# Where TensorE transposes the first quantised tile of a pair: between the halves of a later product, or ahead of both

## The chip, the core and the metric

One core of one Trainium2 chip runs the kernel. The metric is the device time of one execution in microseconds (us); the time before is the median of three runs. Five engines work beside each other, each through its own instructions in order, and meet at semaphores: TensorE (PE: matmuls and transposes), VectorE (DVE), ScalarE (ACT), GpSimd (POOL) and SyncE (SP, which only starts transfers here).

## The reference, cut to what matters

2048 tokens of 512 numbers pass two stages: a gated feed-forward whose weights are chosen by the token's id (an expert mixture), and then a quantised feed-forward ("BitLinear"). The change lies in the second, of which this is the core:

```
xq = act_quant(rms_norm(layer_norm(x)));  z = xq @ wq1.T + b1        # 512 -> 2048
h  = gelu(silu(z));   n = layer_norm(h) * ln_g + ln_b                # over 2048
s  = 127 / max|rms_norm(n)| per token;  q2 = clip(round(rms_norm(n) * s)) / s
out = x + q2 @ wq2.T + b2                                           # 2048 -> 512
```

## The kernel before, in words

The 2048 tokens lie in 16 tiles of 128. A first part sorts the tokens by expert, runs the expert feed-forward, quantises the rows that feed the second feed-forward and rounds its weights. Then a loop over 8 pairs of tiles, A = 2n and B = 2n + 1, does what is shown above. There is no planner: each engine has its order written out by hand, and semaphores count finished tiles. In the loop the following steps matter; the line of the instruction stands behind each.

- **z(t,0)** and **z(t,1)**, the two halves of the first product of tile t (`first_half`, L1118 and L1123): each is eight matmuls of 512 columns and two small ones that add the bias, into two of the four PSUM banks 0 to 3. There is one set of these banks, so z(t,h) waits until ACT's silu has read the same half of tile t-1 (`act_ok`).
- ACT: the silu of the two halves (L547), the gelu of the tile (L599), the sum of squares for the variance (L605), and later the sum of squares of the normed rows (L612).
- DVE: negative mean and centring (L960, L965), scale and shift (L972), largest magnitude (L976), four small ones for the scale of the quantisation (L981 to L988).
- POOL: two small powers (L454, L460), the quantisation to integers, **q2(t)** (L464), and the scattered store of a finished tile (L468).
- **T(t)**, 16 transposes of q2(t) on TensorE (`transpose_q2`, L1186) into PSUM banks 4 and 5. There is one set of these as well: T(t) waits until DVE has read T(t-1) out (`q2T_ok`).
- **E(t)**, that read-out on DVE (`evacuate_q2`, L955).
- **P2(t)**, the second product (`second_product`, 16 matmuls, L1193), and **O(t)**, DVE's scaling of it and the sum with the residual (`output`, L996).

TensorE's order in pair n is: z(A+4,0), T(A), z(A+4,1), T(B), P2(A), z(B+4,0), z(B+4,1), P2(B). The z's belong to tiles four and five further on, so they are there in the pairs 0 to 5 only; tiles 0 to 3 have theirs ahead of the loop (L1196 to L1202). DVE's order from E(B-2) to E(A) of a pair is fixed in L1003 to L1021:

```
centre(A, 0); centre(B, 1)
if n: evacuate_q2(B - 2, 1)
scale_shift(A, 0)
if n: output(A - 2, 0)
scale_shift(B, 1); largest, row_scale, quant_scale for A, then for B
if n: output(B - 2, 1)
evacuate_q2(A, 0)
```

So in pair n DVE ends with O(B-2) and E(A) and goes on to the centring of the next pair, then E(B), and so on. POOL's order in a pair is both powers for the variance, a store, both powers for the second norm, q2(A), q2(B), a store.

Of the kernel before, what the change touches and what calls it, by code (L numbers as in the profile page):

```python
# [47 lines left out]
def build(nc, x, itok, ctx, w1, b1, ln_g, ln_b, w2, b2, out):  # L48
# [7 lines left out]
    with stack:  # L56
# [165 lines left out]
        def bank(n, k=1):  # L222
            return ps[:, n * 512:(n + k) * 512]
# [49 lines left out]
        PAIRS = T // 2  # L273
# [20 lines left out]
        def after(eng, s, v):  # L294
            if v > 0:
                eng.wait_ge(s, v)
# [730 lines left out]
        def _(pe):  # L1027
# [80 lines left out]
            def first_half(t, h):  # L1108
                if t == 0 and h == 0:
                    for part in range(2):  # L1110
                        pe.wait_ge(wT_in[0][part], 16 * PIECES // 2)
                    pe.wait_ge(b1_rows_in, 12 * 16)
                pe.wait_ge(q1T_ok, t + 1)
                after(pe, act_ok, 2 * (t - 1) + h + 1)
                pe.wait_ge(inv_rows_ok, 2 if t < T // 2 else 4)
                for n in (2 * h, 2 * h + 1):
                    for k in range(KD):
                        nc.tensor.matmul(bank(n), q1T[:, t * D + k * P:t * D + (k + 1) * P],  # L1118
                                         w1T[:, n * 4:(n + 1) * 4, k, :], start=(k == 0), stop=False)
                at = t % (T // 2) * P  # L1120
                for n in (2 * h, 2 * h + 1):
                    row = n % 2 * 32
                    last = nc.tensor.matmul(bank(n), inv_rows[2 * t // T][row:row + 6, at:at + P],  # L1123
                                            b1_rows[row:row + 6, n * 512:(n + 1) * 512], start=False, stop=True)
                last.then_inc(z_ok, 1)

            def first_product(t):
                for h in range(2):
                    first_half(t, h)
# [52 lines left out]
            def transpose_q2(t, p):  # L1182
                pe.wait_ge(q2_ok, t + 1)
                after(pe, q2T_ok, t)
                for k in range(KF):
                    last = nc.tensor.transpose(ps_t2[:, k * P:(k + 1) * P], q2_half[p][:, k * P:(k + 1) * P], ident[:, :])  # L1186
                last.then_inc(tr2, 1)

            def second_product(t, p):
                pe.wait_ge(q2T_ok, t + 1)  # L1190
                after(pe, o_ok, t - 1)
                for k in range(KF):
                    last = nc.tensor.matmul(ps_o[p], q2T[p][:, k * P:(k + 1) * P], w2T[:, k, :], start=(k == 0), stop=(k == KF - 1))  # L1193
                last.then_inc(mmo, 1)
# [9 lines left out]
                pe.wait_ge(wT_in[1][part], 16 * PIECES // 2)  # L1204
            for n in range(PAIRS):
                A, B = 2 * n, 2 * n + 1
                if n < PAIRS - 2:
                    first_half(A + 4, 0)
                transpose_q2(A, 0)
                if n < PAIRS - 2:  # L1210
                    first_half(A + 4, 1)
                transpose_q2(B, 1)
                second_product(A, 0)
                if n < PAIRS - 2:
                    first_product(B + 4)
                second_product(B, 1)
# [26 lines left out]
```

## Time and profile before

| | |
|---|---|
| median of three runs | 365.94 us (365.35 to 366.01) |
| the profiled execution | 365.66 us, its span 363.9 us |
| mean granted TensorE clock | 0.957 of 2.4 GHz |
| PE busy | 286.1 us, 79% of the span |
| DVE busy | 299.9 us, 82% |
| ACT busy | 275.9 us, 76% |
| POOL busy | 215.7 us, 59% |

Time in the trace is counted from the start of the span. The loop over the pairs, as TensorE sees it, begins at about 205 us, and its last store is issued at 359.4 us. "Busy" counts the time in which an engine has an instruction in work; the ends of matmuls are modelled. The clock row tells which of the two levels TensorE was granted: 1.00 is 2.4 GHz, 0.50 is 1.2 GHz, and a value between them is a stretch with both.

### The profile page before, as it was taken

To read this page: it belongs to the slowest core of one execution; us is meant where nothing else is said; L and a number is where in the kernel's file an instruction comes from. 1 tells how busy PE (TensorE), PEld (TensorE's weight loads), DVE (VectorE), ACT (ScalarE), POOL (GpSimd) and SP (SyncE) were. 2 spreads that over 40 slices of the span, in tenths; PEclk is the share of its full clock that TensorE was granted. 3 is DMA by queue.
4 is the path that set the end of the run, shared out by engine and by line. 5 is a ranking of instruction groups with operands and counts; after the bars stand their busy time and mean duration, and the time that the engine had idled before them with its cause. 6 is when DMAs were issued, how large, how long until landed. Compare 5 with 4: busy or idle time off the path is not lost.

```text
span 363.9 us, 6163 instructions
## 1 busy us (share of the span) xinstructions
PE 286.1 (79%) x1802; PEld 144.7 (40%) x1802; DVE 299.9 (82%) x509; ACT 275.9 (76%) x302; POOL 215.7 (59%) x262
## 2 busy tenths in 40 slices
PE   0336779889989989979881899989797979768283
PEld 0224445445546544434330244435353534334141
DVE  5759874589998898999838899999999999999931
ACT  3855865999886668646679899999999999995300
POOL 3462375456776888666516556657575657486722
PEclk9999899999999999999995889999999999999669
DMA  6916979200051089349990000000000100000001
GB/s 221 329 38 198 380 268 357 63 3 0 2 101 17 3 143 145 64 82 182 217 216 2 3 0 29 31 29 31 29 31 2 51 9 29 31 29 29 30 31 58
DMA packets 27151, 31.92 MB, mean 88 GB/s; under 512 B 18144, under 2 KB 18160, under 8 KB 26352
## 3 DMA queue, kind: packets, MB, share of 16 engines
q1 hardware_dynamic: 22448, 18.94, 18.6%
q0 software_dynamic: 4672, 12.59, 13.9%
q8 instruction: 17, 0.28, 0.3%
q14 instruction: 14, 0.11, 0.1%
HBM read 23.09 MB, written 4.19 MB: 75 GB/s over the span
## 4 chain that ended last, share of the span: by engine, by line
PE 39%; DVE 27%; issue 15%; POOL 9%; ACT 6%; DVEq 1%; POOLq 0%; ACTq 0%
PE ps L1084 14%; PE ps L1118 9%; PE ps L1193 8%; DVE stage L972 5%; DVE pair_s L976 4%; PE ps L1186 3%; PE ps L1048 2%; POOL stage L464 2%; DVE q_row L902 2%; POOL stage L445 2%; POOL h_buf L437 2%; PE ps L1123 1%; DVE stage L955 1%; ACT ct L519 1%; DVE x_slots L888 1%
## 5 line engine op out<-in xcount | busy, mean ns | idle before, releaser
L1118 PE MATMUL ps<-halves,q1T 128*128 128x512 f16 x256 | 64.0, 395 | 19.2 <-issue 10.3
L1084 PE MATMUL ps<-ct,hT 128*128 x228 | 56.7, 386 | 5.9 <-issue 3.6
L1193 PE MATMUL ps<-halves,stage 128*128 128x512 f16 x256 | 59.8, 389 | 1.2 <-DVE stage L955 1.2
L1084 PE MATMUL ps<-ct,gT 128*128 x228 | 52.4, 380 | 3.9 <-ACT gT L562 2.8
L468 POOL DMA_INDIRECT out_dram<-ct,gidx x16 | 27.9, 1744 | 35.9 <-DVE ct L996 34.8
L1118 PEld LDWEIGHTS ps<-halves,q1T 128*128 128x128 f16 x256 | 24.1, 101 | 50.9 <-issue 28.1
L547 ACT ACTIVATE stage<-ps,a 128x1024 f32<-128x1024 f32 x32 | 34.6, 1104 | 7.3 <-PE ps L1123 7.2
L972 DVE SCALAR_TENSOR_TENSOR stage<-stage,pair_s,ct 128x2048 f32<-128x2048 f32 x16 | 37.5, 2343 | 1.2 <-POOL pair_s L454 1.2
L965 DVE SCALAR_TENSOR_TENSOR stage<-stage,pair_s,hT 128x2048 f32<-128x2048 f32 x16 | 37.6, 2353 | 0.6
L1193 PEld LDWEIGHTS ps<-halves,stage 128*128 128x128 f16 x256 | 24.7, 100 | 31.2 <-issue 4.1
L976 DVE TENSOR_REDUCE pair_s<-stage 128x1 f32<-128x2048 f32 x16 | 36.4, 2277 | 0.0
L464 POOL TENSOR_SCALAR stage<-stage,pair_s 128x2048 f32<-128x2048 f32 x16 | 31.6, 1978 | 7.9 <-DVE pair_s L988 7.2
L612 ACT ACTIVATE ct<-stage 128x2048 bf16<-128x2048 f32 x16 | 30.6, 1910 | 5.9 <-DVE stage L972 5.9
L605 ACT ACTIVATE ct<-stage,pair_s 128x2048 bf16<-128x2048 f32 x16 | 32.0, 2000 | 2.8 <-DVE pair_s L960 2.5
L1084 PEld LDWEIGHTS ps<-ct,hT 128*128 x228 | 21.7, 99 | 29.1 <-issue 11.0
L1084 PEld LDWEIGHTS ps<-ct,gT 128*128 128x128 f16 x228 | 22.0, 97 | 27.3 <-issue 6.1
L562 ACT ACTIVATE gT<-ps 128x1024 f16<-128x1024 f16 x19 | 19.3, 1016 | 16.3 <-PE ps L1048 16.2
L599 ACT ACTIVATE stage<-stage 128x2048 f32<-128x2048 f32 x16 | 30.5, 1908 | 0.1
L1186 PE MATMUL ps<-ident,stage 128*128 128x128 f16 x256 | 18.8, 232 | 13.0 <-POOL stage L464 11.6
L433 POOL TENSOR_SCALAR q_row<-q_row,qmul 128x512 f32<-128x512 f32 x16 | 15.7, 982 | 17.2 <-DVE qmul L937 17.2
L955 DVE TENSOR_SCALAR stage<-ps 128x2048 f16<-128x2048 f16 x16 | 19.5, 1221 | 6.2 <-PE ps L1186 6.2
L387 POOL DMA_INDIRECT x_slots<-in_x_dram,gidx x16 | 16.0, 1001 | 13.6 <-DVE gidx L694 9.0
(174 smaller groups left out, 572.8 us busy)
## 6 DMA issues: line engine op xcount, KB each, us to landing
stage<-in_L_ffn_w_dram SPq DMA_DIRECT2D x2, 4096.0 KB, 15.2
stage<-in_ctx_dram SPq DMA_DIRECT2D x4, 1024.0 KB, 8.9
x_slots<-in_L_ffn_b_dram POOLq DMA_DIRECT2D x4, 1024.0 KB, 9.9
hT<-in_L_ffn_ln_g_dram SPq DMA_DIRECT2D x1, 1024.0 KB, 7.6
ct<-in_L_ffn_ln_b_dram SPq DMA_DIRECT2D x1, 1024.0 KB, 7.7
x_slots<-in_x_dram,gidx POOLq DMA_INDIRECT x16, 3.7
out_dram<-ct,gidx POOLq DMA_INDIRECT x16, 4.1
halves<-stage SPq DMA_TRANSPOSE x14, 3.3
```

The source lines that it names most:

```text
L464: nc.gpsimd.tensor_scalar(q2[p], nrm[p], qmul2[:, p:p + 1], MAGIC + HALF_BITS, ALU.mult, ALU.add).then_inc(q2_ok, 1)
L547: nc.scalar.activation(hid[p][:, part], ps_z[:, part], ACT.Silu, scale=a1[:, t:t + 1]).then_inc(act_ok, 1)
L599: nc.scalar.activation(hid[p], hid[p], ACT.Gelu, accum_out=hsum[:, p:p + 1]).then_inc(gelu_ok, 1)
L605: nc.scalar.activation(squares, hid[p], ACT.Square, bias=negmu[:, p:p + 1], accum_out=ssq[:, p:p + 1]).then_inc(ssq_ok, 1)
L612: nc.scalar.activation(squares, nrm[p], ACT.Square, accum_out=ssr[:, p:p + 1]).then_inc(ssr_ok, 1)
L965: nc.vector.scalar_tensor_tensor(nrm[p], hid[p], negmu[:, p:p + 1], g_bc, ALU.add, ALU.mult).then_inc(cen_ok, 1)
L972: nc.vector.scalar_tensor_tensor(nrm[p], nrm[p], rstd3[:, p:p + 1], b_bc, ALU.mult, ALU.add).then_inc(nrm_ok, 1)
L976: nc.vector.tensor_reduce(am2[:, p:p + 1], nrm[p], AX.X, ALU.max, apply_absolute_value=True).then_inc(am2_ok, 1)
L1084: last = nc.tensor.matmul(dst, lhsT(a * KD + k), ct[:, bass.ds(off + (b * KD + k) * D, D)], start=(n == 0 and k == 0), stop=(n == 2 and k ...
L1118: nc.tensor.matmul(bank(n), q1T[:, t * D + k * P:t * D + (k + 1) * P], w1T[:, n * 4:(n + 1) * 4, k, :], start=(k == 0), stop=False)
L1186: last = nc.tensor.transpose(ps_t2[:, k * P:(k + 1) * P], q2_half[p][:, k * P:(k + 1) * P], ident[:, :])
L1193: last = nc.tensor.matmul(ps_o[p], q2T[p][:, k * P:(k + 1) * P], w2T[:, k, :], start=(k == 0), stop=(k == KF - 1))
```

## The change: what it does

In the loop the half z(A+4,0) is no longer issued ahead of T(A), but behind it, with z(A+4,1) right after it. TensorE's order in pairs 0 to 5 becomes T(A), z(A+4,0), z(A+4,1), T(B), P2(A), z(B+4,0), z(B+4,1), P2(B). Nothing else differs; `first_product(t)` is `first_half(t, 0)` and then `first_half(t, 1)`.

```
             for n in range(PAIRS):
                 A, B = 2 * n, 2 * n + 1
-                if n < PAIRS - 2:
-                    first_half(A + 4, 0)
                 transpose_q2(A, 0)
                 if n < PAIRS - 2:
-                    first_half(A + 4, 1)
+                    first_product(A + 4)
                 transpose_q2(B, 1)
                 second_product(A, 0)
                 if n < PAIRS - 2:
```

## Rows read from the trace of the kernel before

**Rows 1.** Windows view: length; PE, PEld, DVE, ACT, POOL busy; clock; DMA.
```profile
276.10:295.50 19.40, 17.47 (x104) 8.02 (x104) 18.73 (x21) 18.71 (x19) 12.51 (x12) 1.00 0.07 27
```

**Rows 2.** Timeline, pair 5: start, length, engine, line, operation, idle before it and releaser.
```profile
303.34 1.97 POOL L464 TENSOR_SCALAR stage<-stage,pair_s 128x2048 f32<-128x2048 f32 x1
303.88 1.89 PE L1118 MATMUL ps<-halves,q1T 128*128 128x512 f16 x8
...
306.03 1.07 PE L1186 MATMUL ps<-ident,stage 128*128 128x128 f16 x16
306.06 0.75 DVE L996 SCALAR_TENSOR_TENSOR ct<-ps,pair_s,x_slots 128x512 f32<-128x512 f32 x1
...
307.13 1.22 DVE L955 TENSOR_SCALAR stage<-ps 128x2048 f16<-128x2048 f16 x1 [0.32 <-PE ps L1186]
...
309.98 3.62 PE L1193 MATMUL ps<-halves,stage 128*128 128x512 f16 x16
...
310.90 2.00 ACT L605 ACTIVATE ct<-stage,pair_s 128x2048 bf16<-128x2048 f32 x1 [0.36 <-DVE pair_s L960]
...
313.17 1.22 DVE L955 TENSOR_SCALAR stage<-ps 128x2048 f16<-128x2048 f16 x1
...
315.52 1.89 PE L1118 MATMUL ps<-halves,q1T 128*128 128x512 f16 x8 [1.93 <-issue]
316.56 0.74 DVE L996 SCALAR_TENSOR_TENSOR ct<-ps,pair_s,x_slots 128x512 f32<-128x512 f32 x1
316.68 1.91 ACT L612 ACTIVATE ct<-stage 128x2048 bf16<-128x2048 f32 x1 [0.25 <-DVE stage L972]
```

**Rows 3.** Timeline, pair 6, the first without z: T(A), O, E(A), T(B).
```profile
324.76 1.07 PE L1186 MATMUL ps<-ident,stage 128*128 128x128 f16 x16 [1.32 <-POOL stage L464]
...
325.45 0.75 DVE L996 SCALAR_TENSOR_TENSOR ct<-ps,pair_s,x_slots 128x512 f32<-128x512 f32 x1
...
326.12 1.21 DVE L955 TENSOR_SCALAR stage<-ps 128x2048 f16<-128x2048 f16 x1
...
327.72 1.07 PE L1186 MATMUL ps<-ident,stage 128*128 128x128 f16 x16 [1.89 <-POOL stage L464]
```

**Rows 4.** Timeline, DVE: E(A) of pair 1, and an O in pair 3.
```profile
229.55 1.23 DVE L955 TENSOR_SCALAR stage<-ps 128x2048 f16<-128x2048 f16 x1 [0.71 <-PE ps L1186]
...
267.63 0.75 DVE L996 SCALAR_TENSOR_TENSOR ct<-ps,pair_s,x_slots 128x512 f32<-128x512 f32 x1 [0.31 <-issue]
```

**Rows 5.** Timeline, pair 0 and the start of pair 1.
```profile
208.65 1.14 PE L1186 MATMUL ps<-ident,stage 128*128 128x128 f16 x16 [1.73 <-POOL stage L464]
...
209.59 3.54 PE L1118 MATMUL ps<-halves,q1T 128*128 128x512 f16 x8
...
213.38 1.07 PE L1186 MATMUL ps<-ident,stage 128*128 128x128 f16 x16
...
215.87 1.22 DVE L955 TENSOR_SCALAR stage<-ps 128x2048 f16<-128x2048 f16 x1
...
218.55 1.89 PE L1118 MATMUL ps<-halves,q1T 128*128 128x512 f16 x8 [0.65 <-issue]
219.26 0.74 DVE L996 SCALAR_TENSOR_TENSOR ct<-ps,pair_s,x_slots 128x512 f32<-128x512 f32 x1
...
222.30 1.91 ACT L612 ACTIVATE ct<-stage 128x2048 bf16<-128x2048 f32 x1
...
225.43 1.97 POOL L464 TENSOR_SCALAR stage<-stage,pair_s 128x2048 f32<-128x2048 f32 x1
...
228.10 0.74 DVE L996 SCALAR_TENSOR_TENSOR ct<-ps,pair_s,x_slots 128x512 f32<-128x512 f32 x1
```

**Rows 6.** Windows view: the clock in pair 0 and in pair 6.
```profile
209.60:213.10 3.50, 3.50 (x13) 1.09 (x10) 3.23 (x3) 3.50 (x5) 0.95 (x1) 0.53 0.00 0
...
314.90:334.30 19.40, 14.37 (x88) 6.77 (x89) 19.05 (x21) 16.71 (x17) 13.52 (x12) 1.00 0.07 28
```

**Rows 7.** Timeline, pair 7: its T(A).
```profile
343.77 1.89 PE L1186 MATMUL ps<-ident,stage 128*128 128x128 f16 x16 [6.70 <-POOL stage L464]
```

More of the change, by code:

```diff
@@ L1206, in _ @@
                 A, B = 2 * n, 2 * n + 1
-                if n < PAIRS - 2:
-                    first_half(A + 4, 0)
                 transpose_q2(A, 0)
                 if n < PAIRS - 2:
-                    first_half(A + 4, 1)
+                    first_product(A + 4)
                 transpose_q2(B, 1)
```

## The prediction
> **What bounds the kernel now.** I read the windows view first, cut into stretches of one pair, to see whether one engine is full. In a pair of 19.40 us DVE is busy for 18.73, ACT for 18.71, PE for 17.47 and POOL for 12.51, at a clock of 1.00 [rows 1]: two engines are nearly full, and neither alone explains the period. So the timeline comes next, for what each waits for inside a pair. In pair 5 DVE stands idle once: E(A) at 307.13 waits 0.32 us for T(A), which runs from 306.03 to 307.10. T(A)'s input was long there: POOL's q2(A) ended at 303.34 + 1.97 = 305.31. What held T(A) was z(A+4,0), in PE's queue ahead of it from 303.88 to 306.03, 2.15 us with its bias matmuls [rows 2]. Behind E(A) come DVE's centring, ACT's sums of squares and silu, and on that silu PE waits 1.93 us before z(B+4,0) at 315.52 [rows 2]; from there z(B+4) and P2(B) lead to the next z(A+4,0) and T(A). That closes a ring through three engines, and z(A+4,0) stands in it. The reader is to see that the 0.32 us are DVE's only wait in the pair, and so the end of what can be won there.
>
> What a pair costs when T(A) is not held stands in the same trace. Pair 6 has no z: its T(A) waits for POOL alone and ends at 325.83, O follows at 325.45, and E(A) at 326.12 starts with no wait, 0.67 us behind O [rows 3]; in pair 5 it was 307.13 - 306.06 = 1.07 us [rows 2]. E(A) of pair 5 to E(A) of pair 6 is 326.12 - 307.13 = 18.99 us [rows 2, 3]; the four periods before it, from pair 1 to pair 5, take 307.13 - 229.55 = 77.58, or 19.40 each [rows 2, 4].
>
> **The change, steady pairs.** Added and removed instructions: none. Ten matmuls of z(A+4,0) with their three waits move behind T(A); no DMA moves, and no instruction of SP or POOL is passed. T(A) now waits for q2(A) at the head of PE's queue, with both z's behind it.
>
> Worked on pair 5's clock times. T(A) starts 0.05 behind q2(A), at 305.36, and ends at 306.43. DVE's O starts at 306.06, so E(A) starts at 306.06 + 0.67 = 306.73: T(A) is 0.3 early, and E(A) comes 0.40 sooner. The z's run for 2 x 2.15, to about 310.7, and T(B) ends 1.07 later, at 311.8 at the latest (groups on PE overlap by some 0.2 us). E(B) is due at 313.17 - 0.40 = 312.77, so T(B) has 1.0 us left. P2(A) ended at 309.98 + 3.62 = 313.60, 6.50 behind T(A) with one half between them; with two it ends 8.65 behind, at 315.08. O(A) is due at 316.56 - 0.40 = 316.16, 1.1 us later [rows 2]. PE was waiting for ACT's silu until 315.52; that comes 0.40 sooner with DVE, at 315.12, so z(B+4,0) starts as early as it can. z(B+4) and P2(B) end at 315.1 + 4.3 + 3.6 = 323.0, about 1.3 us ahead of the next T(A) at 324.36. So the delay of the z's is hidden by PE's old wait of 1.93 us, and the new idle stretch stands ahead of T(A).
>
> What is late next is DVE itself. ACT could do a pair in about 18.8: its period of 19.40 less its two waits for DVE, 0.36 and 0.25 [rows 2]. So the period becomes DVE's 18.99. One period has an extra idle of 0.31 ahead of an O [rows 4], with no releaser but "issue"; before, the wait for T(A) covered it. I let it recur. Four periods then take 4 x 18.99 + 0.31 = 76.27 instead of 77.58: **-1.31 us**. Between zero (another wait takes its place) and 4 x 0.41 = 1.62 (the idle doesn't recur) I take this, since the row of pair 6 is the very order that the change makes.
>
> **The change, the first pair.** Here it costs. T(0) already waits for POOL, 1.73 us, and starts at 208.65; z(4,0) ran before it in time that was idle [rows 5]. Now z(4,0) comes behind. In the row, z(4,1) took 213.38 - 209.59 = 3.79 us there, as the clock had fallen to 1.2 GHz: 0.53 in that stretch [rows 5, 6]. So z(4,0) takes 3.79, z(4,1) at the upper level again 2.15, and T(1) runs from 215.53 to 216.60. E(1) starts at 216.63 instead of 215.87: +0.76. P2(0) takes 3.62 [rows 2] less the overlap of 0.2, to 220.05, which is 0.06 past what O(0) would need (219.26 + 0.76, and 0.03 from end to start): +0.82 on DVE. The O ahead of pair 1's E(A) moves from 228.10 to 228.92, and E(A) starts 0.67 later, at 229.59; it was 229.55, since 0.71 us of wait for T(2) are now filled [rows 4, 5]. T(2) is no sooner: z(5,0) starts at 220.05 instead of 218.55. ACT had about 0.5 us to spare there (the half's matmuls began at 218.55 and took 2.15; its silu ended when the square sum began, at 222.30, and takes about 1.1 of that), so that sum comes 1.05 later, and q2(2), at 225.43 before, at 226.48; it ends at 228.45, T(2) at 229.57 [rows 5]. Both paths give 229.6: **+0.05 us**. Bounds: below, zero, since E(A) was at its wait's end before too; above, the rival on the first pair.
>
> Pairs 6 and 7 have no z and move as a block.
>
> **Sum.** -1.31 + 0.05 = -1.26. The profiled execution took 365.66 us with a span of 363.9, so 364.4; counted from the median of the runs, 365.94, it is 0.28 more, 364.7. I say 364.6, and for this case 363.9 to 365.0: 365.66 - 1.62 is 364.0, and the upper end leaves the first pair 0.3 us.
>
> **The clock in the steady pairs.** In pair 6 PE idled 1.32 us, ran the 16 transposes of T(A) at 324.76, idled 1.89 and ran the 16 of T(B) at 327.72, with no other matmul from 323.44 to their end, and the clock stayed at 1.00 [rows 3, 6]. The changed pairs leave less: 1.3 us idle and one T. The Trainium skill (TensorE: Matmul & The Clock Gate, Part 4: PE-mode transpose) says that transposes do not hold the full clock as matmuls do. By that rule the move would take the matmuls out of the very stretch ahead of T(A) and let the clock fall; pair 6 speaks against it. What it would make of the time is the second rival.
>
> **Rivals.**
> *The clock falls sooner in the first pair.* PE now stands idle for 3.9 us ahead of 208.65, the 1.73 of the row and z(4,0)'s 2.15 [rows 2, 5]. Then T(0) may run at 1.2 GHz as T(14) did behind 6.70 us of idle, 1.89 us [rows 7]: T(1) ends at 208.65 + 1.89 - 0.2 + 3.79 + 2.15 + 1.07 = 217.35, E(1) is 1.51 late, and E(A) of pair 1 comes at 228.10 + 1.51 + 0.06 + 0.67 = 230.34, +0.8. Sum -1.31 + 0.8 = -0.5: 365.2, no difference to be told. For it: the longer idle. Against: the low stretch lasted 3.50 us in the row [rows 6], and would have to last 5. With both z's low another 3.79 - 2.15 = 1.64 comes on top: 366.8.
> *The clock falls in steady pairs* (the other side: slower). In each pair in which a half runs at the lower level PE loses 1.64; T(B)'s 1.0 covers part, and E(B) comes 0.64 late. From the second such pair on the gain is gone: four give -1.26 + 2.56 = +1.3, 367.0. For it: 1.3 + 1.07 = 2.4 us without a matmul of the products in each pair, in one piece. Against: pair 6, and 1.93 us of idle in each pair now at 1.00 [rows 1, 2].
> *DVE finds another wait.* T(A) is only 0.3 us ahead of E(A); if q2(A), which hangs on ACT's last sum of squares and POOL's powers, comes that much later once DVE runs at 18.99, half of the gain stays: -0.6, 365.1.
>
> **Chances.** The forecast 0.60; first pair low 0.18 (0.03 of it with both halves); steady pairs low 0.10 (0.07 slower, 0.03 no difference); another wait 0.12. A measurement of this kernel tells 0.2%, 0.73 us, from no change. Faster: the forecast's 0.60 and 0.01 of the last, 0.61. Slower: 0.03 + 0.07 = 0.10. Within: 0.29. The range reaches from the forecast's low end of 363.9 past the cases of no difference to 366.2; beyond it lie the slower cases and little else.
>
> **What would show it.** E(A) of pairs 2 to 5 with no wait for PE and 18.99 us apart; 0.67 between O and E(A); PE idle about 1.3 us ahead of each T(A) and no longer 1.93 ahead of z(B+4,0); E(A) of pair 1 within 0.3 us of 229.55; the clock at 1.00 from about 214 to 335. It is wrong if E(B) or O(A) waits for PE, if the clock row shows a half in pairs 1 to 5, or if E(A) of pair 1 is a microsecond late.

## The result and the profile after

Over 20 runs of each, the changed kernel takes 0.9966 of the time before, 95% interval 0.9950 to 0.9981; a second set, 7 and 18 runs, gives 0.9954 (0.9936 to 0.9971). So it is faster, by 0.3 to 0.5%. The medians of the first set are 365.50 us after (364.53 to 366.98) and 367.22 before. That is not the 365.94 that stood ahead: the 20 runs of the kernel before lie in two groups, 8 from 365.35 to 366.02 and 12 from 366.70 to 367.99, and the three runs shown and the profiled one were all of the lower group.

The profiled execution of the changed kernel took 366.98 us, the longest of its 20, with a span of 365.25. It was profiled twice more, and so was the kernel before. This table cuts the executions at the same instructions; all times are starts or differences of starts in the timelines (the first column is [rows 2, 4, 5, 7]'s execution):

| us | before | before_b | before_c | after | after_again | after_c |
|---|---|---|---|---|---|---|
| execution | 365.66 | 367.25 | 365.82 | 366.98 | 365.29 | 366.30 |
| start of q2(0) | 206.62 | 208.91 | 206.89 | 208.75 | 208.60 | 208.64 |
| q2(0) to E(A) of pair 1 | 22.93 | 23.10 | 22.94 | 24.14 | 23.04 | 23.84 |
| E(A), pair 1 to pair 5 | 77.58 | 77.59 | 77.58 | 76.42 | 76.42 | 76.40 |
| E(A), pair 5 to pair 7 | 38.57 | 38.57 | 38.57 | 38.58 | 38.59 | 38.58 |
| E(A) of pair 7 to the last O | 12.19 | 11.22 | 12.08 | 11.32 | 10.79 | 11.07 |

The four periods of the loop, the change's own place, are the same to 0.02 us in every execution, and 1.16 us shorter after. All that varies lies outside them. The timeline of the changed kernel in pair 5 answers to [rows 2] and the start of [rows 3]:

```profile
305.92 1.97 POOL L464 TENSOR_SCALAR stage<-stage,pair_s 128x2048 f32<-128x2048 f32 x1
307.95 1.07 PE L1186 MATMUL ps<-ident,stage 128*128 128x128 f16 x16 [1.32 <-POOL stage L464]
308.64 0.75 DVE L996 SCALAR_TENSOR_TENSOR ct<-ps,pair_s,x_slots 128x512 f32<-128x512 f32 x1
...
309.31 1.22 DVE L955 TENSOR_SCALAR stage<-ps 128x2048 f16<-128x2048 f16 x1
...
313.15 1.07 PE L1186 MATMUL ps<-ident,stage 128*128 128x128 f16 x16
314.06 3.62 PE L1193 MATMUL ps<-halves,stage 128*128 128x512 f16 x16
315.36 1.22 DVE L955 TENSOR_SCALAR stage<-ps 128x2048 f16<-128x2048 f16 x1
317.72 1.89 PE L1118 MATMUL ps<-halves,q1T 128*128 128x512 f16 x8
318.76 0.74 DVE L996 SCALAR_TENSOR_TENSOR ct<-ps,pair_s,x_slots 128x512 f32<-128x512 f32 x1
...
328.31 1.22 DVE L955 TENSOR_SCALAR stage<-ps 128x2048 f16<-128x2048 f16 x1
```

The reader is to see that T(10) starts right behind q2(10), at 307.95; that TensorE's idle time, 1.32 us, now stands there and no longer ahead of z(B+4,0) at 317.72; and that E(A) at 309.31 follows O by 0.67 with no wait, as in pair 6 before. T(11) ends at 314.22, 1.14 ahead of E(B). From E(A) at 309.31 to the next at 328.31 it is 19.00 us; it was 19.40.

The first pair answers to [rows 5]:

```profile
208.75 3.94 POOL L464 TENSOR_SCALAR stage<-stage,pair_s 128x2048 f32<-128x2048 f32 x2
210.87 1.86 PE L1186 MATMUL ps<-ident,stage 128*128 128x128 f16 x16 [3.12 <-POOL stage L464]
212.53 3.62 PE L1118 MATMUL ps<-halves,q1T 128*128 128x512 f16 x8
...
216.62 1.95 PE L1118 MATMUL ps<-halves,q1T 128*128 128x512 f16 x8
218.82 1.07 PE L1186 MATMUL ps<-ident,stage 128*128 128x128 f16 x16
...
219.93 1.23 DVE L955 TENSOR_SCALAR stage<-ps 128x2048 f16<-128x2048 f16 x1 [1.04 <-PE ps L1186]
```

T(0) ran for 1.86 us and z(4,0) for 3.62, both at the lower level, and E(1) waited 1.04 us for T(1); before, it waited for nothing. The windows view of the same execution (columns as in [rows 1]) gives the clock, and the busy times of one steady pair:

```profile
209.95:216.75 6.80, 5.88 (x27) 2.95 (x28) 3.91 (x5) 6.43 (x8) 3.07 (x4) 0.50 0.01 2
216.80:325.00 108.20, 101.88 (x596) 45.84 (x595) 104.94 (x111) 104.46 (x102) 73.85 (x69) 1.00 0.07 28
```
```profile
290.30:309.30 19.00, 17.64 (x106) 7.95 (x105) 18.65 (x21) 18.59 (x19) 13.53 (x13) 1.00 0.08 28
```

The clock is at 0.50 for 6.80 us in the first pair, twice as long as in [rows 6], and at 1.00 through all steady pairs. In a steady pair DVE is busy for 18.65 of 19.00 us and ACT for 18.59.

### The profile page after: what moved, and what is told of

It is laid out like the page before. It is cut to its first block, busy times and chain, and to the rows that moved or that the text cites. A ratio compares the mean times of both kernels' runs of the same rounds, so it can differ in the third digit from the quotient of the medians.

```text
span 365.3 us, 6163 instructions
## 1 busy us (share of the span) xinstructions
PE 290.5 (80%) x1802; PEld 147.8 (40%) x1802; DVE 300.0 (82%) x509; ACT 275.5 (75%) x302; POOL 220.5 (60%) x262
## 4 chain that ended last, share of the span: by engine, by line
DVE 37%; PE 28%; issue 19%; POOL 8%; ACT 5%; DVEq 1%; POOLq 0%; ACTq 0%
PE ps L1084 14%; DVE pair_s L976 7%; DVE stage L972 7%; PE ps L1118 4%; DVE stage L955 4%; PE ps L1193 2%; PE ps L1048 2%; DVE q_row L902 2%; PE ps L1067 2%; PE ps L1186 2%; POOL stage L445 2%; POOL h_buf L437 2%; DVE ct L996 2%; DVE halves L765 1%; DVE x_slots L888 1%
## 5 line engine op out<-in xcount | busy, mean ns | idle before, releaser
L1118 PE MATMUL ps<-halves,q1T 128*128 128x512 f16 x256 | 65.0, 400 | 9.5 <-ACT stage L547 8.9
L468 POOL DMA_INDIRECT out_dram<-ct,gidx x16 | 35.3, 2206 | 35.5 <-DVE ct L996 34.3
L1186 PE MATMUL ps<-ident,stage 128*128 128x128 f16 x256 | 20.3, 242 | 20.1 <-POOL stage L464 18.7
L1186 PEld LDWEIGHTS ps<-ident,stage 128*128 128x128 f16 x256 | 17.3, 109 | 25.6 <-POOL stage L464 20.9
```

The costliest lines, as they stand in the source:

```text
L468: nc.gpsimd.indirect_dma_start(out=out_rows, out_offset=bass.IndirectOffsetOnAxis(ap=gidx[:, t:t + 1], axis=0), in_=o_sb[p], in_offset=Non ...
```

## Experiments

**The first pair alone, and all but the first pair.** Two kernels split the change. In `e1_pair0_old` pair 0 keeps the old order:

```
+                if n == 0:
+                    first_half(A + 4, 0)
                 transpose_q2(A, 0)
-                if n < PAIRS - 2:
+                if n == 0:
+                    first_half(A + 4, 1)
+                elif n < PAIRS - 2:
                     first_product(A + 4)
```

> The change in pairs 1 to 5 only; pair 0 has z(4,0) ahead of T(0) as before. Theory: q2(0)'s start to E(A) of pair 1 is 22.9 us as before, the four periods behind it take 76.3 to 76.5, so the time is 1.2 us under before (ratio 0.9967), and 0.1 to 1.2 us under the changed kernel. Rival (the first pair costs nothing, its loss in the profile belonged to that one run): the same as the changed kernel, and the whole gain is in both.

It took 0.9925 of the time before (0.9901 to 0.9948). From q2(0) to E(A) of pair 1 it needed 22.53 us, 0.4 less than expected, and the periods behind took 76.42. Pair 1 has the new order there, so T(2) no longer stands behind z(6,0), and the 0.71 us for which E(A) of pair 1 waited before [rows 4] are gone:

```profile
226.12 1.97 POOL L464 TENSOR_SCALAR stage<-stage,pair_s 128x2048 f32<-128x2048 f32 x1 [0.15 <-DVE pair_s L988]
228.15 1.07 PE L1186 MATMUL ps<-ident,stage 128*128 128x128 f16 x16 [1.34 <-POOL stage L464]
...
229.45 1.22 DVE L955 TENSOR_SCALAR stage<-ps 128x2048 f16<-128x2048 f16 x1
```

In `e2_pair0_only` it is the other way round: pair 0 has the new order, pairs 1 to 5 the old one.

```
+                if 0 < n < PAIRS - 2:
+                    first_half(A + 4, 0)
                 transpose_q2(A, 0)
-                if n < PAIRS - 2:
+                if n == 0:
                     first_product(A + 4)
+                elif n < PAIRS - 2:
+                    first_half(A + 4, 1)
```

> The change in pair 0 only; pairs 1 to 5 have z(A+4,0) ahead of T(A) as before. Theory: q2(0)'s start to E(A) of pair 1 is 23.0 to 24.2 us instead of 22.9, the periods behind are 19.40 each, the time is 0.1 to 1.2 us over before (ratio 1.0003 to 1.0033). Rival (the first pair costs nothing): ratio 1.000, and E(A) of pair 1 at 22.9.

It took 1.0035 (1.0010 to 1.0060): slower than before. Its 12 runs lie from 366.09 to 371.03 us, and the profiled one is the shortest of them; why the others are longer is not shown. The four periods took 77.59, and from q2(0) to E(A) of pair 1 it was 24.35 us, 1.4 more than before and a little over what was expected:

```profile
227.44 1.89 PE L1118 MATMUL ps<-halves,q1T 128*128 128x512 f16 x8
...
229.59 1.07 PE L1186 MATMUL ps<-ident,stage 128*128 128x128 f16 x16
...
230.69 1.22 DVE L955 TENSOR_SCALAR stage<-ps 128x2048 f16<-128x2048 f16 x1 [1.21 <-PE ps L1186]
```

Behind the late T(1) the whole of TensorE's work is late, z(6,0) still stands ahead of T(2), and E(A) waits 1.21 us. The first pair costs 1.4 us by itself. In the full change, pair 1's own new order gives most of it back where the clock is low as briefly as here: after_again, below, needs 23.04. The rival, that it costs nothing, falls; and e1, without it, is faster than the changed kernel in both its sets (0.9925 against 0.9966 and 0.9954, though with the second the intervals overlap).

**How much the clock has in it.** `e3_warm_pair0` is the changed kernel with TensorE kept busy while it waits for q2(0):

```
                 A, B = 2 * n, 2 * n + 1
+                if n == 0:
+                    for k in range(14):
+                        nc.tensor.matmul(bank(6), q1T[:, k % KD * P:(k % KD + 1) * P], w1T[:, 0:4, k % KD, :],
+                                         start=True, stop=True)
                 transpose_q2(A, 0)
```

> The changed kernel with 14 extra matmuls of 512 columns (into a bank that nothing reads until P2 writes it anew) ahead of T(0), 3.0 us, in the time in which TensorE waits for q2(0). If the clock makes the first pair's loss: T(0) takes 1.07 us, each half of z(4) 2.15, T(1) ends about 6.2 us behind T(0)'s start, E(1) and O(0) wait for nothing, and q2(0)'s start to E(A) of pair 1 is 22.9 us; the time is 1.2 us under before (ratio 0.9967). If the order itself makes it (two halves ahead of T(1), whatever the clock): E(A) of pair 1 is at 23.7 or more, and the time that of the changed kernel.

It took 0.9922 (0.9898 to 0.9946), less than expected. The work is that of the changed kernel and 14 matmuls more, and the granted clock is 1.00 from 208 to 218 us; the first pair took 22.08 us, the least of all:

```profile
211.29 1.07 PE L1186 MATMUL ps<-ident,stage 128*128 128x128 f16 x16
212.19 1.89 PE L1118 MATMUL ps<-halves,q1T 128*128 128x512 f16 x8
...
214.34 1.90 PE L1118 MATMUL ps<-halves,q1T 128*128 128x512 f16 x8
216.49 1.07 PE L1186 MATMUL ps<-ident,stage 128*128 128x128 f16 x16
218.44 1.22 DVE L955 TENSOR_SCALAR stage<-ps 128x2048 f16<-128x2048 f16 x1
```

T(1) ends 6.27 us behind T(0)'s start, where it was 9.02 in the first profile of the changed kernel, and E(1) waits for nothing. So with the clock up the new order loses nothing in the first pair; it loses where it meets the low level. The old order hardly feels that level there: its first pair took 22.93 to 23.10 in the three profiles of before, with the low level in two of them and, in before_b, with the clock at 1.00 all through it.

**The same kernels again.** `after_again`, `after_c`, `before_b` and `before_c` have no edit.

> The changed kernel once more, for a second look at its first pair. Theory (the change pays 1.2 us in the periods from pair 1 to pair 5 and costs in the first pair an amount that the clock sets): E(A) of pair 1 to E(A) of pair 5 is 76.3 to 76.5 us again; q2(0)'s start to E(A) of pair 1, 22.93 us before and 24.14 in the first profile of the changed kernel, lies anywhere from 22.9 to 24.2, by the clock of z(4,0) and z(4,1); time 0.9950 to 0.9981 of before. Rival (the first pair always costs the same): 24.1 again.

> The changed kernel, a third profile. Theory: E(A) of pair 1 to pair 5 76.42; q2(0) to E(A) of pair 1 between 23.0 and 24.2; E(A) of pair 7 to the last O between 10.6 and 12.3, half a microsecond for each that the clock's last rise comes later behind E(A). Rival (the changed order always ends with a tail under 11.4, and part of the gain lies there): 10.7 to 11.3 whenever the clock rises.

The first pair took 23.04 us in the one and 23.84 in the other, 24.14 in the first profile: the cost isn't fixed. In after_c, too, T(0) ran low, and the low level lasted as long as in the first profile:

```profile
210.76 1.86 PE L1186 MATMUL ps<-ident,stage 128*128 128x128 f16 x16 [3.53 <-POOL stage L464]
...
219.51 1.22 DVE L955 TENSOR_SCALAR stage<-ps 128x2048 f16<-128x2048 f16 x1 [0.73 <-PE ps L1186]
```

In after_again the clock was low for half as long (0.50 from 211.0 to 214.3 us), z(4,0) took 3.30 to the start of z(4,1), and E(1) waited 0.18. The end of after_c, 11.07 us from E(A) of pair 7 to the last O with the clock back 4.9 behind that E(A), fits its theory and its rival alike.

> The kernel before, a second profile. Its runs lie in two groups, 365.4 to 366.0 and 366.4 to 368.7 us, and the first profile is of the lower one. Theory (where TensorE's clock changes its level differs from run to run, and that moves the parts outside the steady pairs): the periods from pair 1 to pair 5 are 77.58 us again, and the differences lie in q2(0)'s start (206.3 to 209.3 so far), q2(0) to E(A) of pair 1 (22.9 and up) and E(A) of pair 7 to the last O (10.6 to 12.2). Rival (in the upper group the clock falls in steady pairs of the kernel before, and the change heals that): a profile of the upper group shows a clock of 0.50 between 215 and 325 us and periods of 19.6 or more.

> The kernel before, a third profile, with the same theories: periods of 77.58 in all and the differences outside the steady pairs, or a clock of 0.50 in steady pairs and longer periods.

before_b is of the upper group (367.25) and before_c of the lower (365.82). The steady pairs are the same in both, 19.39 to 19.40 each, with no low clock in them, so the rival falls. The groups part far ahead of the loop. The first difference is at one group of instructions, 16 transposes of the first part, at 32.4 us. First the kernel before in its first profile, then before_b:

```profile
32.36 1.07 PE L1067 MATMUL ps<-ident,halves 128*128 128x128 f16 x16 [0.71 <-DVE halves L765]
```
```profile
32.37 1.89 PE L1067 MATMUL ps<-ident,halves 128*128 128x128 f16 x16 [0.72 <-DVE halves L765]
```

The group takes 1.07 us or 1.89, as the clock has come up or not. In the nine other profiles of kernels with the same work up to q2(0), too, the short form goes with a start of q2(0) at 206.3 to 207.0 and the long one with 208.6 to 209.3. That is 2 us. The step at 32 us is only 0.8 of it: the same DVE instructions start 0.78 later in before_b at 47 us (L745, 47.99 against 47.21) and 1.91 later at 55 us (L749, 57.45 against 55.54). Between the two the clock differs again: it is low from 42.3 to 45.6 us in before (0.50) and from 49.5 to 52.7 in before_b (0.52). The short form at 32 us alone does not decide the start: e7, below, has it, but its low stretch comes at 49.0 to 52.2 (0.54), and it is 1.15 late at 55 us. Nearly all of the 2 us is there before a sixth of the run is over; it goes with TensorE's clock, and it has nothing to do with the change, which lies in the loop.

**How much room is left behind T(A).** In `e4_plus8` and `e5_plus4` TensorE has extra matmuls there, K = 8 and 4, which the next instructions overwrite:

```
                 transpose_q2(A, 0)
                 if n < PAIRS - 2:
+                    if n:
+                        pe.wait_ge(act_ok, 2 * (A + 3) + 1)
+                        for k in range(K):
+                            nc.tensor.matmul(bank(k % 2), q1T[:, (A + 4) * D + k % KD * P:(A + 4) * D + (k % KD + 1) * P],
+                                             w1T[:, 0:4, k % KD, :], start=True, stop=True)
                     first_product(A + 4)
```

> The changed kernel with eight extra matmuls of 512 columns behind T(A) in pairs 1 to 5 (into the two banks that z(A+4,0) then writes anew): 1.73 us more on TensorE ahead of T(B). Theory (E(B) and O(A) have 1.0 to 1.1 us left, DVE is the bound): each period grows by 1.73 - 1.1 = 0.65, and E(A) of pair 1 to pair 5 goes from 76.42 to about 79.0. Rival (TensorE's idle 1.3 us ahead of T(A) is the room there is): 0.43 each, 78.1. Rival (no room, TensorE is the bound): 1.73 each, 83.3.

78.83 us for the four periods, 2.41 more (one of them grew by 0.33, the others by 0.69 or 0.70). In pair 2:

```profile
256.27 3.62 PE L1193 MATMUL ps<-halves,stage 128*128 128x512 f16 x16
256.47 1.22 DVE L955 TENSOR_SCALAR stage<-ps 128x2048 f16<-128x2048 f16 x1 [0.55 <-PE ps L1186]
...
259.92 0.75 DVE L996 SCALAR_TENSOR_TENSOR ct<-ps,pair_s,x_slots 128x512 f32<-128x512 f32 x1
```

E(B) waits 0.55 us for T(B), and O(A) comes right behind P2(A)'s end at 259.89. Of 1.73 us, 1.04 went into the room: both rivals fall.

> The same with four extra matmuls, 0.86 us. Theory: under the room of 1.0 to 1.1 us, so nothing moves: 76.42 from pair 1 to pair 5. Rival (no room): 0.86 each, 79.9.

76.40: 0.86 us more on TensorE in each pair moved nothing.

**What bounds it next.** `e6_dve_less` takes the largest magnitude over half of the row only:

```
-                nc.vector.tensor_reduce(am2[:, p:p + 1], nrm[p], AX.X, ALU.max, apply_absolute_value=True).then_inc(am2_ok, 1)
+                nc.vector.tensor_reduce(am2[:, p:p + 1], nrm[p][:, 0:F // 2], AX.X, ALU.max, apply_absolute_value=True).then_inc(am2_ok, 1)
```

> The changed kernel with the search for the largest magnitude over half of each row only (1024 of 2048 elements, so the scale is another): DVE has 2 x 1.1 us less to do in a pair. Theory (DVE's 19.0 us is the bound after the change, and ACT's 18.8 stands close behind): E(A) of pair 1 to pair 5 goes from 76.42 to about 75.1, four periods of 18.8, and ACT waits for DVE no more. Rival (DVE is the only bound): 16.8 each, 67.4. Rival (TensorE's ring still holds the loop): 76.4 as now.

74.36 us, four periods of 18.59. With 2.1 us less to do in a pair DVE gains 0.4 only. One pair in the windows view, and E(A) at its end:

```profile
267.72:286.31 18.59, 17.64 (x105) 7.93 (x104) 16.58 (x21) 18.45 (x19) 12.06 (x13) 1.00 0.08 30
```
```profile
286.31 1.22 DVE L955 TENSOR_SCALAR stage<-ps 128x2048 f16<-128x2048 f16 x1 [1.01 <-PE ps L1186]
```

ACT is busy for 18.45 of 18.59 us and DVE waits again. So DVE was the bound after the change, and ACT stands 0.4 us behind it (0.2 was expected: ACT's estimate of 18.8 counted its two named waits and not the short gaps).

**The two orders with the clock held up.** `e7_after_warm` adds to e3's 14 matmuls 32 of the same kind ahead of z(3,0) and 28, into bank 0, ahead of T(14):

```
             pe.wait_ge(inv_rows_ok, 4)
+            for k in range(32):
+                nc.tensor.matmul(bank(6), q1T[:, k % KD * P:(k % KD + 1) * P], w1T[:, 0:4, k % KD, :],
+                                 start=True, stop=True)
             first_product(3)
...
+                if n == PAIRS - 1:
+                    pe.wait_ge(act_ok, 2 * T)
+                    for k in range(28):
+                        nc.tensor.matmul(bank(0), q1T[:, k % KD * P:(k % KD + 1) * P], w1T[:, 0:4, k % KD, :],
+                                         start=True, stop=True)
```

> The changed kernel with TensorE kept busy in its three long waits of the loop's first and last pairs: 32 extra matmuls ahead of z(3,0), 14 ahead of T(0), 28 ahead of T(14), none of them in a steady pair. Theory (the parts outside the steady pairs are set by the level of the clock): q2(0) starts about 1.5 us sooner, q2(0) to E(A) of pair 1 is 22.1, the four periods 76.4, and from E(A) of pair 6 to the last O it is 3 us less, as T(14), T(15) and both P2 run at 2.4 GHz: about 5 to 6 us under before in all, ratio 0.984 to 0.987. Rival (the clock matters little there, since DVE sets the pace): the time of the changed kernel with a warm first pair, 364.6.

361.44 us (360.53 to 361.89), 0.9864 of before (0.9840 to 0.9888), and the fastest of all. The end of the loop, to be held against [rows 7]:

```profile
341.80 1.07 PE L1186 MATMUL ps<-ident,stage 128*128 128x128 f16 x16 [0.41 <-POOL stage L464]
...
344.75 1.07 PE L1186 MATMUL ps<-ident,stage 128*128 128x128 f16 x16 [1.89 <-POOL stage L464]
345.66 7.07 PE L1193 MATMUL ps<-halves,stage 128*128 128x512 f16 x32
...
352.77 0.75 DVE L996 SCALAR_TENSOR_TENSOR ct<-ps,pair_s,x_slots 128x512 f32<-128x512 f32 x1 [2.70 <-PE ps L1193]
```

Both T's take 1.07 us, where T(14) took 1.89, and the 32 matmuls of both P2 take 7.07. From E(A) of pair 6 to the last O it is 28.62 us, where the changed kernel had 30.37 to 30.90. The 32 matmuls ahead of z(3,0) bring q2(0) closer to the copy of the inverses ahead of it (L869) by 1.6 us: 15.43 instead of 17.05.

`e8_before_warm` is the old order with the same 32 and 28 matmuls, and 6 behind z(4,0) in pair 0.

> The kernel before with TensorE kept busy in the same three places (32 matmuls ahead of z(3,0), 6 between z(4,0) and T(0), 28 ahead of T(14)), so that the two orders are compared without the clock. Theory: q2(0) to E(A) of pair 1 is 22.9, as T(2) still waits behind z(6,0), the periods 77.58, the tail as in the changed kernel that is kept busy; so that one is 1.16 + 0.8 = 2.0 us faster than this one. Rival (the order gains in the steady periods only): 1.2 us.

363.31 us (360.91 to 364.47), 0.9910 of before (0.9878 to 0.9943). The first pair took 22.85 us against 22.32 in e7, the four periods 77.58 against 76.41, from pair 6 to the last O 28.62 in both. The medians lie 1.87 us apart, the two stages 1.70; the order is worth about that where the clock is up, by the runs and by the stages alike. Six and five runs alone would not tell 1.2 from 2.0; that the rival falls is shown by the 0.53 in the first pair.

## Why the prediction was right or wrong

**Right: the ring and its place.** z(A+4,0) ahead of T(A) was in the loop's ring; E(A) now comes 0.67 behind O with no wait, and DVE sets the period. Forecast -1.31 us over the four periods, measured -1.16. The difference lies in two periods: the idle of 0.31 ahead of an O recurred (0.32), and that period took 19.36 where 19.30 was reckoned; the first took 19.06 instead of 18.99.

**Right: what hides the delay.** T(B) had 1.14 us left (forecast 1.0), P2(A) 1.1, TensorE idles 1.32 ahead of T(A) (1.3). e4 and e5 measured the room from both sides.

**Wrong: the first pair.** "+0.05 us" nearly holds where the clock is low for as long as in the first profile of before: after_again took 23.04 us against 22.93, e4 and e5, with the same first pair, 23.03 and 23.04. In the other two of the three profiles of the changed kernel the rival "the clock falls sooner in the first pair" came true, with +0.9 and +1.2 (0.8 was worked out). It had been given a chance of 0.18, with the argument that the low stretch lasted 3.50 us in the row; that row was one draw of something that varies, about 3.4 us in two profiles of before, none in before_b, 6.8 in after. The step that failed is taking the length of a low stretch from one execution, and with it the term of +0.05, which came to between +0.1 and +1.2 against the 22.93 of the row.

**Wrong: the base of the time.** By the sum the ratio is 364.4 / 365.66 = 0.9966, and 0.9966 was measured. That they agree to the last digit is luck: the periods gave less than forecast and the first pair cost clearly more in two of three profiles, and what makes up for it is no term of the sum. And the time was given as 364.6, "counted from the median of the runs, 365.94", and the kernel came to 365.50; from the 367.22 that 20 runs of the kernel before give, 364.6 would have been a gain of 2.6 us, twice the 0.34% measured. The mis-sized term is the 365.94: three runs of the lower of two groups, 1.3 us under the median, and nothing in the prediction allowed for runs that differ by 2 us ahead of the loop. It is this term that put the range too low: 367.22 less the sum's 1.26 is 365.96, where 365.50 was measured and 363.9 to 365.0 had been given.

**Wrong: "pairs 6 and 7 have no z and move as a block".** Up to E(A) of pair 7 they do, 38.57 and 38.58. From there to the last O it was 10.6 to 12.2 us in the twelve profiles without extra matmuls there, and went with when the clock comes up behind E(A). The windows view shows it, first for before, then for after_again:

```profile
349.00:352.85 3.85, 3.85 (x10) 1.36 (x9) 1.20 (x1) 0.00 (x0) 0.00 (x0) 0.50 0.04 15
352.90:357.85 4.95, 4.95 (x23) 2.06 (x21) 0.75 (x1) 0.00 (x0) 0.98 (x1) 1.00 0.07 26
```
```profile
348.30:350.95 2.65, 2.65 (x18) 1.83 (x17) 1.02 (x1) 0.00 (x0) 0.55 (x1) 0.50 0.29 105
351.00:357.40 6.40, 6.40 (x30) 2.72 (x28) 0.90 (x2) 0.00 (x0) 0.98 (x1) 1.00 0.05 20
```

The rise comes 7.2 us behind E(A) (345.70) in the one and 4.3 behind it (346.65) in the other, and the last O 12.19 and 10.79 behind it: half a microsecond for each that the rise comes later. This stays open: the ratios are larger than periods and first pair explain. Those give -1.16 + 0.1 to 1.2 for the changed kernel, and 1.25 to 1.7 were measured; the rest can lie in this last stretch, 10.6 to 11.3 in seven of the profiles with the new order in the steady pairs and 11.2 to 12.2 in the four with the old. But the eighth, e6, has the new order and 12.08, so it would be the moment at which the loop ends against the clock's changes, not the order; what ties the two together was not tried. Another cause is not ruled out either: the start differs by 2 us between executions, only the profiled ones show which they had, and a share that differs between two sets moves the ratio. The ratio of e1, 0.9925, is open in the same way: its stages give 1.6 us of the 2.7.

**The rivals on the other side.** No steady pair ran at the lower level in any profile, so that one fell. The row that spoke against it spoke too loudly, though: in pair 6, where the first profile of before kept 1.00 through two groups of transposes [rows 3, 6], the clock was low in five of those twelve: before_b, after, after_c, e1 and e2. In the first profile of the changed kernel:

```profile
329.40:332.80 3.40, 2.89 (x19) 2.14 (x20) 3.33 (x5) 3.31 (x5) 3.23 (x2) 0.50 0.00 0
```

The rule of the Trainium skill (TensorE: Matmul & The Clock Gate, Part 4: PE-mode transpose), by which transposes do not hold the clock as matmuls do, agrees with those five profiles of pair 6 and not with the other seven; in the steady pairs, with one group of transposes and 1.3 us idle in a piece, the clock stayed. The fall in pair 6 cost nothing: E(A) of pair 7 came 38.58 us behind that of pair 5. "DVE finds another wait" did not come: T(A) ends 0.29 us ahead of E(A), as reckoned.

## What to carry to other kernels

Where no engine is full, look for the one short wait of the fullest engine and follow what stands in the queue ahead of its releaser: 0.32 us of wait was worth 0.40 in a full period and 0.29 over the four, and the next bound, ACT, stood 0.4 behind. Work that fills a wait in a steady loop can be the work that is late in the first turn, so the first turn wants its own sum, at either level of the clock. And a difference of a third of a per cent wants its base from many runs: one profile's low stretch and three runs' median were both one draw of two.

## What the hardware showed

The runs show that TensorE's clock level can move a run by more than the change does: executions of the same work differ by 2.0 us at the start and by 1.1 in the changed kernel's first pair, and the last stretch differs by up to 1.6, as the same instructions run at either level (16 transposes in 1.07 or 1.89 us). The Trainium skill (TensorE: Matmul & The Clock Gate, Part 1) says that the point at which the clock comes up varies from run to run, and puts the loss at under 1% of a typical span; the traces agree with the first. For the second, matmuls with no use but to keep TensorE busy in three waits took 0.9% off the old order here (e8: 0.9910), which agrees with it; with the new order it was 1.36% in all (e7: 0.9864). Between executions of one order the four periods differed by 0.02 us at most.
